# Reordering in three stages of a thirteen-layer kernel: where gates, bends, cuts, logits, squares and a column sum are issued

## The diff under test

In the first grouped-experts stage it issues the router's logits behind the up product instead of between gate and up, makes the second weight cut before the norm product of the last chunk, and drops a wait of GpSimd for the cuts. In the scan stage it starts four of the six dense passes three or four slots earlier and moves some of their pauses; it issues ScalarE's squashes (the SiLU of convolution and gate) at fixed slots 14 or 26 of a turn and the bends (SiLU and GELU of the dense passes) exactly at their dense slot; every squash and every bend loads its own table before and the exponential's behind. Before, three pairs of squash and gate bend fell into one slot (59, 175 and 287) and shared the loads; now the pairs are in slots 58 and 59, 174 and 173, 282 and 283. In the soft experts the four squares move from GpSimd to ScalarE, laced with the inversions, and VectorE's last sum over the experts moves in front of the four scalings.

```diff
@@ -868,8 +868,6 @@
                         if not again and i == CUT_FROM:
                             pe.wait_ge(lo_made, 1)
                         three_products(bank[i % 2 * 2], 0, m, c).then_inc(gate_ready, 1)
-                        if cuts_first and i == 0:
-                            logits()
                         if i >= 2:
                             pe.wait_ge(product_done, i - 1)
                         elif i == 0:
@@ -934,7 +932,7 @@
                 norm.tensor(pe, behind=(turn_most, spread_most) if cuts_first else ())
                 pe.wait_ge(g.loaded[router.pack], 16)
                 for i in range(ALL + LAG):
-                    if i == router.LOGITS_AT and not cuts_first:
+                    if i == router.LOGITS_AT:
                         logits()
                     if i == router.TURN_AT:
                         turn()
@@ -1000,8 +998,6 @@
                     nc.gpsimd.tensor_tensor(cut[:, 1, here], left[:, 0:COLS], cut[:, 0, here], ALU.subtract).then_inc(lo_made, 1)
 
                 nc.gpsimd.memset(weights[:], 0.0).then_inc(cleared, 1)
-                if cuts_first:
-                    pool.wait_ge(lo_made, MATRICES)
                 cut_inputs(1)
                 if cuts_beside:
                     make_lo(0)
@@ -1098,9 +1094,9 @@
                 if cuts_first:
                     make_cuts(0)
                 norm.vector(dve, 2)
-                norm.vector(dve, 3)
                 if cuts_first:
                     make_cuts(1)
+                norm.vector(dve, 3)
                 if cuts_beside:
                     find_most(0)
                 product(0)
@@ -1808,8 +1804,8 @@
     FIRST = 3
     ORDER = (3, 0, 1, 2)
     HIDDEN, ROW = 6, 51
-    DENSE_AT = (46, 101, 163, 219, 274, 325)
-    PAUSES = ((25,), (2, 31), (38,), (44,), (), (2,))
+    DENSE_AT = (46, 101, 160, 215, 270, 321)
+    PAUSES = ((25,), (2, 31), (41,), (48,), (), (6,))
     BACK_AT = (39, 71, 103, 136, 201, 263, 327)
 
     def job_of(t):
@@ -1864,12 +1860,6 @@
         if t < FIRST:
             return t + 1
         return job_of(t) if t >= CHUNKS and t % 2 == 0 else None
-
-    def squash_slot(t):
-
-        if prepares(t):
-            return SLOTS * t + (14 + late(t) if late(t) else 15)
-        return SLOTS * t + (31 if t in (4, 8) else 27) if gate_job(t) is not None else None
 
     def ended_job(t):
 
@@ -1902,8 +1892,6 @@
         return DENSE_AT[d] + o + 4 * sum(p <= o for p in PAUSES[d])
 
     dense_slot = {place(d, o): (d, o) for d in range(HIDDEN) for o in range(ROW)}
-    bend_slot = {place(d, o) // 2 * 2 + 1: (d, name) for d in range(HIDDEN) for name, o in (("h1", 33), ("h2", 46))}
-    bend_slot |= {place(d, 13) - (d == 2): (d, "gate") for d in range(HIDDEN)}
     back_slot = {at + 2 * half: (j, half) for j, at in enumerate(BACK_AT) for half in range(2)}
     starts = ({"centre": 0, "mean": 2, "out": 48} | {("gate", m): 6 + 2 * m for m in range(HID)} | {("up", m): 14 + 2 * i for i, m in enumerate(ORDER)}
               | {("h1", m): 22 + 3 * m for m in range(HID)} | {("h2", m): 35 + 3 * m for m in range(HID)})
@@ -2363,7 +2351,7 @@
                         act.wait_ge(spare_free, spare_at[("back", j - Z_RING, 1)] + 1)
                     nc.scalar.copy(z[:, j % Z_RING, half, :], PRE).then_inc(pre_free, 1)
 
-                def squash(ju, jz, bends_next):
+                def squash(ju, jz):
 
                     nc.scalar.preload_act_table_set("silu_and_others")
                     if ju is not None:
@@ -2372,8 +2360,7 @@
                     if jz is not None:
                         act.wait_ge(pre_free, pre_at[("gate", jz, 1)] + 1)
                         nc.scalar.activation(z[:, jz % Z_RING], z[:, jz % Z_RING], ACT.Silu).then_inc(z_ready, 1)
-                    if not bends_next:
-                        nc.scalar.preload_act_table_set("natural_log_exp_and_others")
+                    nc.scalar.preload_act_table_set("natural_log_exp_and_others")
 
                 def keep_parts(t):
 
@@ -2437,8 +2424,8 @@
                             invert(j)
                         if at in (10, 13):
                             keep_conv(j, int(at == 13))
-                        if SLOTS * t + s == squash_slot(t):
-                            squash(j, None, SLOTS * t + s in bend_slot)
+                        if at == 14:
+                            squash(j, None)
                         if at == 17:
                             keep_parts(t + 1)
                         if at == 19:
@@ -2459,8 +2446,8 @@
                     if gate_job(t) is not None:
                         if s in (20, 25):
                             keep_gate(gate_job(t), int(s == 25))
-                        if SLOTS * t + s == squash_slot(t):
-                            squash(conv_job(t), gate_job(t), SLOTS * t + s in bend_slot)
+                        if s == 26:
+                            squash(conv_job(t), gate_job(t))
                     if ended_job(t) is not None and s == 6:
                         keep_sums(ended_job(t))
                     if t == 0 and s == 30:
@@ -2474,8 +2461,7 @@
 
                 def bend(d, name, home, function, scale, done, table):
 
-                    if table:
-                        nc.scalar.preload_act_table_set(table)
+                    nc.scalar.preload_act_table_set(table)
                     act.wait_ge(spare_ready, spare_at[(d, (name, HID - 1))] + 1)
                     nc.scalar.activation(home[:, HID - 1, :], SPARE, function, scale=scale[:, HID - 1:HID]).then_inc(spare_free, 1)
                     nc.scalar.activation(home[:, 0:HID - 1, :], home[:, 0:HID - 1, :], function).then_inc(done, 1)
@@ -2496,21 +2482,21 @@
                         nc.scalar.activation(d_scale, d_scale, ACT.Exp, scale=-0.5).then_inc(d_rstd, 1)
                     if o in (7, 9, 11):
                         keep_scaled(d, "gate", (o - 7) // 2, high, ffn["s1"])
+                    if o == 13:
+                        bend(d, "gate", high, ACT.Silu, ffn["s1"], gated, "silu_and_others")
                     if o in (24, 27, 30):
                         keep_scaled(d, "h1", (o - 24) // 3, high, ffn["sh1"])
+                    if o == 33:
+                        bend(d, "h1", high, ACT.Gelu, ffn["sh1"], act_done, "gelu_and_others")
                     if o in (37, 40, 43):
                         keep_scaled(d, "h2", (o - 37) // 3, low, ffn["sh2"])
+                    if o == 46:
+                        bend(d, "h2", low, ACT.Gelu, ffn["sh2"], act_done, "gelu_and_others")
 
                 def slot(t, s):
                     chain(t, s)
                     if SLOTS * t + s in dense_slot:
                         dense(*dense_slot[SLOTS * t + s])
-                    if SLOTS * t + s in bend_slot:
-                        d, name = bend_slot[SLOTS * t + s]
-                        if name == "gate":
-                            bend(d, name, high, ACT.Silu, ffn["s1"], gated, None if SLOTS * t + s == squash_slot(t) else "silu_and_others")
-                        else:
-                            bend(d, name, {"h1": high, "h2": low}[name], ACT.Gelu, ffn["s" + name], act_done, "gelu_and_others")
 
                 def first_silu(j, half):
                     act.wait_ge(conv_ready, 2 * j + half + 1)
@@ -3482,6 +3468,10 @@
                             raise_e(n + 1, 0)
                             raise_across(n)
                             keep(n + 1, 3)
+                    def square(j):
+                        act.wait_ge(centred, j + 1)
+                        nc.scalar.activation(fixed_(rstd, j), fixed_(z, j), ACT.Square).then_inc(squared, 1)
+
                     def invert(j):
                         act.wait_ge(var_ready, j + 1)
                         nc.scalar.activation(fixed_(rstd, j), bank[VAR[j]], ACT.Ln, bias=g.eps5).then_inc(logged, 1)
@@ -3491,8 +3481,12 @@
                     for q in range(PARTS):
                         keep_flip(TILES - 2, q)
                     raise_across(TILES - 1)
+                    square(0)
+                    square(1)
                     for j in range(PARTS):
                         invert(j)
+                        if j + 2 < PARTS:
+                            square(j + 2)
                     for j in range(PARTS):
                         act.wait_ge(scaled, j + 1)
                         nc.scalar.activation(fixed_(z, j), fixed_(z, j), ACT.Tanh).then_inc(tanh_ready, 1)
@@ -3540,9 +3534,6 @@
                         nc.gpsimd.tensor_tensor(e, e, over_slots(total[:, (TILES - 1) % 2, c * PE_:(c + 1) * PE_]),
                                                 ALU.mult).then_inc(share_ready, 1)
                     lower_across(TILES - 1)
-                    for j in range(PARTS):
-                        pool.wait_ge(centred, j + 1)
-                        nc.gpsimd.tensor_tensor(fixed_(rstd, j), fixed_(z, j), fixed_(z, j), ALU.mult).then_inc(squared, 1)
```

(2 more changed lines are left out.)

## What the kernel has to compute

```python
# grouped experts (L1_ffn, called twice): scores = sigmoid(x @ router.T), four of 16 experts kept
g = einsum('th,eih->tei', x, gate_w); u = einsum('th,eih->tei', x, up_w)
routed = einsum('te,teh->th', combine, einsum('tei,ehi->teh', silu(g) * u, down_w))
...
# scans and dense (L2_attn_a, L2_ffn, L2_attn_b, L2_ffn): 256 channels x 16 states, three scans
h = exp(delta * A) * h + delta * u * B ;  y = sum_n h * C ;  y = (y + D * u) * silu(z)
# L2_ffn: gate = silu(x @ w1.T * s1), times x @ w2.T * s2, then two gelu layers of 512, then w3
...
# soft experts (L3_ffn, called twice)
logits = (einsum('tzd,ed->tze', x, phi_w) + phi_b).reshape(t, z, 64, 32)
D = softmax(logits, axis=3); C = softmax(logits, axis=2)
X = clip(einsum('tznp,tzd->npd', D, x), -33000.0, 65000.0)
mu = mean(X); var = mean(square(X - mu)); X = tanh((X - mu) * rsqrt(var + 1e-5))
Y = einsum('tznp,npH->tzH', C, einsum('npd,ndH->npH', X, expert_w) + expert_b)
```

## Where the time went without the edit

| what | before |
|---|---|
| median of 3 runs | 3140.71 us (3135.47 to 3144.05) |
| the profiled execution's own time | 3135.47 us |
| its span in the profile | 3133.7 us |
| PE busy | 2880.1 us (92%) |
| DVE busy | 2174.8 us (69%) |
| ACT busy | 1630.6 us (52%) |
| POOL busy | 1124.1 us (36%) |

### Profiler output for the unedited kernel

How to read it: one execution, slowest core, us unless ns; L and a number is a source line. 1 busy time by engine, 2 the same in 40 slices (tenths; PEclk the granted TensorE clock), 3 DMA queues, 4 the chain that set the end, 5 groups by cost and what they waited for, 6 DMA issues and landing times. The chain is left out here.

```text
span 3133.7 us, 59098 instructions
## 1 busy us (share of the span) xinstructions
PE 2880.1 (92%) x22949; PEld 1661.3 (53%) x22949; DVE 2174.8 (69%) x4853; ACT 1630.6 (52%) x3273; POOL 1124.1 (36%) x542
## 2 busy tenths in 40 slices
PE   8888899999899999998978998898899889998998
PEld 3333334444799999743434544554453345574547
DVE  5777645655777777776679888878861559926991
ACT  3555553443333333336366777777753557726761
POOL 1111120000200000000078879887930219923991
PEclk8999999999555555699988999999999999999999
DMA  5434414023000000030442333332302001250224
GB/s 154 99 94 103 107 60 123 23 76 102 3 4 4 4 4 4 3 99 13 136 155 89 85 90 99 85 94 87 98 22 105 1 1 81 95 201 6 89 96 200
DMA packets 113495, 234.36 MB, mean 75 GB/s; under 512 B 13761, under 2 KB 50753, under 8 KB 104769
## 3 DMA queue, kind: packets, MB, share of 16 engines
q1 hardware_dynamic: 113216, 230.59, 23.5%
HBM read 185.71 MB, written 44.83 MB: 74 GB/s over the span
## 5 line engine op out<-in xcount | busy, mean ns | idle before, releaser
L1451 PE MATMUL psum<-h_ring,h_parts 128*128 128x4 f16 x12264 | 478.3, 168 | 0.5 <-DVE h_ring L1594 0.4
L2738 DVE TENSOR_TENSOR_SCAN s_hh<-psum,s_dbu 128x512 f32<-128x512 f32 x384 | 445.4, 1204 | 43.8 <-ACT psum L2349 41.0
L2608 POOL TENSOR_TENSOR s_dbu<-s_du,s_bb 128x1024 f32<-128x1024 f32 x191 | 446.5, 2362 | 39.1 <-DVE s_hh L2738 27.6
L1451 PEld LDWEIGHTS psum<-h_ring,h_parts 128*128 128x128 f16 x12264 | 430.6, 106 | 47.6 <-DVE h_ring L1594 0.8
L1513 ACT ACTIVATE h_now<-psum 128x16 f32<-128x16 f32 x1024 | 189.0, 185 | 324.1 <-PE psum L1451 317.2
L2349 ACT ACTIVATE psum<-s_delta,s_decay 128x512 f32<-128x512 f32 x384 | 255.9, 685 | 94.6 <-DVE s_hh L2738 93.0
L2241 PEld LDWEIGHTS psum<-w_c,s_term 128*128 128x128 f32 x1536 | 198.0, 149 | 131.3 <-issue 113.6
L1002 POOL MEMSET r_weights<- 128x512 f32 x4 | 2.1, 526 | 721.1 <-POOLq L1403 511.3
L1594 DVE TENSOR_SCALAR h_ring<-h_now 128x16 f16<-128x16 f32 x1024 | 178.6, 174 | 118.1 <-ACT h_now L1513 77.3
L2241 PE MATMUL psum<-w_c,s_term 128*128 128x128 f32 x1536 | 231.5, 286 | 5.0 <-ACT s_y L2428 4.7
L1596 DVE SCALAR_TENSOR_TENSOR h_ring<-h_now,h_ring 128x16 f16<-128x16 f32 x1024 | 179.4, 175 | 35.2
(11 more groups left out here) (585 smaller groups left out, 6235.6 us busy)
## 6 DMA issues: line engine op xcount, KB each, us to landing
s_bb<-s_wide SPq DMA_DIRECT2D x192, 256.0 KB, 3.6
x_spill<-x_flip SPq DMA_DIRECT2D x28, 1024.0 KB, 3.8
f_share<-f_wide SPq DMA_DIRECT2D x208, 128.0 KB, 3.2
s_cc<-s_wide SPq DMA_DIRECT2D x60, 256.0 KB, 3.4
a_ks<-a_spread SPq DMA_DIRECT2D x96, 128.0 KB, 3.3
a_qs<-a_spread SPq DMA_DIRECT2D x96, 128.0 KB, 3.9
x_spare<-x_spill SPq DMA_DIRECT2D x4, 2048.0 KB, 11.9
x_raw<-x_spill SPq DMA_DIRECT2D x4, 2048.0 KB, 10.8
```

Of the source, the lines that this page charges most:

```text
L1451: mm = nc.tensor.matmul(here[:, cols], parts[:, part, GROUP * grp + p, :], ring[:, (i - 1) % RING, grp, cut, cols], start=False, stop=True ...
L2608: nc.gpsimd.tensor_tensor(dbu[:, s % D_RING], du[:, t % 2], both(bb[:, s % B_RING, :]), ALU.mult).then_inc(dbu_ready, 1)
L2738: nc.vector.tensor_tensor_scan(hh[:, s % 4, half, :], DECAYS[i % 3], dbu[:, s % D_RING, half, :], 0.0, ALU.mult, ALU.add).then_inc(scan_do ...
```

## Measured

The kernel now needs 0.9% more time.

The changed kernel takes 3168.61 us (median of 4 runs, 3164.98 to 3170.31) against 3140.61 us before: 28.0 us slower, ratio 1.009 with a 95% interval of 1.0077 to 1.0102. The profiled execution took 3163.47 us, its span is 3161.8 us. The forecast was 3152 us, range 3141 to 3166: the direction was right, the size was not, and the time lies outside the range.

A forecast was written before the change was run, and what follows sets the result against it. The prediction took the scan stage to decide, with VectorE busiest and waiting for ScalarE's decays. Its terms, 11 + 2.5 - 1.3 = 12.2 us, gave 3152 us, range 3141 to 3166.

The forecast's parts named there:

- Direction and stage: Scan stage, 730 us for 192 steps: VectorE's wait for ScalarE's decays matters; plus 11 us there; chance of slower 0.62.
- the smaller terms of the other stages: Outside the scans: plus 2.5 us in the first grouped experts, minus 1.3 us in the soft-experts stages together.
- Six table loads: Scan stage: splitting three pairs brings back six loads, 7.7 us of ScalarE, about 6 us of it on the path.
- Squashes and bends between the two decays of a step: Scan stage: some twelve moved to even slots leave VectorE one decay fewer in stock, about 0.4 us each, 5 us.
- The dense passes three or four slots earlier: Scan stage: would meet their buffers sooner, part of the 3130 us case; chance of faster 0.06.
- First grouped experts: Up products wait for the second cut, TensorE idles some 2 us, router gets logits some 3 us later; plus 2.5 us.
- the second cut: First grouped experts: started before the last norm product, should end near 1333.3 instead of 1333.85.
- Soft experts: Each soft-experts stage: last division starts about 6 us sooner, stage gains little; together minus 1.3 us.
- the tanh path: Soft experts: is last once the division starts sooner, and moves by under 1 us.
- a way to a faster kernel: VectorE's slack absorbs split bursts, earlier dense work meets buffers sooner, soft-experts division brings 3 us each: 3130 us; chance 0.06.

## Review

### Why the prediction was wrong in size

- **Direction and stage: right; the wait: only in part.** The forecast said that the scan stage decides, by VectorE's wait for ScalarE's decays. The scans took 28.1 us longer (729.3 to 757.4 us), about the whole 28.0 us that the kernel lost; the smaller terms of the other stages and differences between runs cancel. VectorE's work stayed at 630 us, and its wait for decays rose from 41.0 to 62.4 us. But that wait is one of two ways. A bend also reads the one PSUM bank of the dense pass, and TensorE and behind it VectorE wait until it has. With the six loads alone the scans took 12.7 us more, the wait for decays was 40.8 us, as before, and VectorE's wait for the products of the dense passes went from 4.0 to 10.8 us. In the changed kernel the latter is 9.0 us.
- **Six table loads, counted at 6 us: on the path, as forecast, and 3 us too low.** With only the loads brought back the kernel took 3151.68 us against 3139.93, and the three places where a squash and a gate bend had shared their loads grew by 2.7, 2.7 and 3.7 us, 9.1 in all, for 7.7 us of loads. The Trainium skill, page "ScalarE: Activation LUTs", section "What ACT_TABLE_LOAD costs", gives about 1283 ns for the load and about 1380 ns of drain with it. The trace has the load at 1.28 us, but no such drain: in the changed kernel a load began at 1696.78 us, 0.02 us behind the activation before it, and the next activation began at 1698.07, 1.29 us later.
- **Squashes and bends between the two decays of a step, counted at 5 us: wrong.** The forecast argued that VectorE enters such a block with one decay fewer in stock. It counted some twelve moves; the code makes sixteen, ten squashes and six bends. With the loads back, moving all of them to those slots changed the scans from 742.0 to 741.3 us. The wait for decays did rise, from 40.8 to 55.5 us, but VectorE's other waits fell by as much: it stood before the same blocks of ScalarE, only at another instruction. Some stretches lost (152 to 159: 1.7 us, where a squash came beside a bend), others won (280 to 291: 2.8 us, where squash and bend parted). These places suggest that the distance to the next block matters, and not the side of a decay.
- **The dense passes three or four slots earlier, counted at nothing: the step that failed, and the main cause of the measured outcome.** The forecast named them only as a possible gain. With loads and slots as in the change but the dense passes as before, the scans took 741.3 us and the kernel 3148.52 us; with the earlier passes the scans took 757.4 us and the kernel, with the other two stages changed too, 3168.61 us. So the earlier passes are 16.1 of the 28.1 us. With loads, earlier passes and all blocks in odd slots the kernel took 3172.09 us, as slow as the whole change. The earlier passes add no work (ScalarE is busy for 530.2 and 530.5 us); they move bends next to other work on ScalarE.
- **How they cost.** Three decay banks hold at most three half steps of work for VectorE, 3.45 us of scans in the trace, and some multiplications. A bend with its two loads takes 4.7 us, so alone it costs VectorE a wait of one or two us. Where two blocks meet, the second finds no stock: in slot 248 softplus and gelu bend kept ScalarE for 9.3 us and VectorE waited 6.68 us. Four such new meetings lost 11.8 us in their stretches, and two bends that came among a norm's inversion and a turn's copies lost 6.8. Moving two squashes four slots away from their bends saved 4.8 us at these places (1.5 given back behind), and moving the last dense pass four slots later, onto a squash, cost 2.3 us there and 2.0 behind. Both of these runs moved the total less clearly (3164.24 against 3168.61 us, and 3149.36 against 3148.52), as stretches without any change differ by 2.5 to 3 us between runs. And an empty stock of decays is not all: of the 16.1 us the wait for decays took 6.9 (55.5 to 62.4) and the wait for the products of the dense passes 3.2 (5.8 to 9.0); with all blocks in odd slots, the earlier passes and the loads, these two were 44.5 and 23.9 us. So the share of the dense passes is shown by whole runs. That meetings are how they cost is shown by place only, at two undone, of which one came from the earlier passes, and one made. The 6.8 us at the two other bends are read from the trace and not tested, and how much goes by the decays and how much by the bank of the dense pass stays open.
- **First grouped experts, counted at 2.5 us: the idle time of TensorE right, the size less than half.** The traces say 6.0 us (101.0 to 107.0). TensorE idled for 2.51 us before the up products, where some 2 us were forecast. But the second cut, forecast to end 0.5 us sooner, ended 13.1 us after the stage's first reduction instead of 13.0, and the router's logits were there at 21.4 us instead of 16.0, 5.4 us later and not 3. Two things that add to the time were missed. GpSimd's casts, freed of their wait, now ran beside VectorE's cuts, and both were slower: the second cut's parts took 1.11 and 1.64 us where the same operations took 0.81 and 1.42, and GpSimd's cast and subtraction 1.13 and 2.15 us where they took 0.61 and 1.16. The Trainium skill, page "Trainium Architecture — The Big Picture", section "What this means for kernel authors", says that VectorE and GpSimd share one port pair as an exclusive lock, not a split of bandwidth. The slower durations agree that they disturb each other; that it is a lock these rows do not show. And TensorE, after its idle time, ran the logits at a granted clock of 0.50, which is 1.2 GHz, where the mean over them was 0.62 before, and 5.60 us of logits became 6.84. Without the scan changes the kernel took 3142.24 us, ratio 1.0005 (0.9993 to 1.0017), so at most about 5 us of this reach the end.
- **Soft experts, counted at minus 1.3 us: right in kind, too large.** The division over the experts was expected to start about 6 us sooner and the tanh path to be last then. It was, and it did: 12.9 us after the first mean matmul before, 7.0 after. The stretch from mean to output went from 18.61 to 18.44 us in the second of the two stages, and from 18.62 to 18.43 in the first. That is about 0.2 us in each, where the sum had 1.3 us for both.
- **The range** ended 2.6 us below the measured median, because the earlier dense passes had a price of zero in the sum and were named only as a way to a faster kernel.

### What to carry to other kernels

When an engine in order feeds the bottleneck from a small ring, lay all of its long blocks on one time line before moving any of them. One block may be as long as the ring lasts; a second one close behind finds the ring empty (here each new meeting lost 2.4 to 3.7 us), and a schedule that shifts other work by a few slots can bring them together without adding anything. Look for every way by which the bottleneck hangs on that engine, not the ring alone: a wait under one name can stay the same, or grow, while the time does the opposite, as another wait takes its place. Compare slot by slot, not by totals: unchanged stretches may differ between runs by as much as the effect.

### What was not expected of the hardware

The same operations of VectorE on 1152 columns took 0.81 and 1.42 us alone and 1.11 and 1.64 us with GpSimd's cast and subtraction beside them, and GpSimd's took nearly double (0.61 to 1.13 us and 1.16 to 2.15 us). Slots 328 to 335 of the scans took 17.3 us in the changed kernel and 14.2 us in the one with two squashes moved, which has the same instructions in the same order there; what makes the difference stays open.
